# Adding x in PSUM by TensorE, with ScalarE copying back, another split of the high planes, a fifth product buffer and one clamp moved

**Trace summary.** One profiled execution on the slowest core, in us unless ns is written; L12 is line 12 of the kernel. 1 busy time (PEld: TensorE's weight loads), 2 busy tenths in 40 slices (PEclk: granted clock), 3 DMA queues, 4 the chain that ended last, 5 costly groups with the idle time before them and its releaser, 6 DMA issues.

```text
span 1377.5 us, 11560 instructions
## 1 busy us (share of the span) xinstructions
PE 791.0 (57%) x3126; PEld 408.7 (30%) x3126; DVE 1163.9 (84%) x1419; ACT 815.6 (59%) x645; POOL 477.6 (35%) x501
## 2 busy tenths in 40 slices
PE   0666049999136555555507750699980555565554
PEld 0222024444013333333303320344440233333332
DVE  5788189988879998999758881999796999989995
ACT  0442056337368897999603511644472898979993
POOL 2545033040054543454205541320400554435540
PEclk9998569999668999999958985899995799989997
DMA  7029700003143337333930396000033233363354
GB/s 288 0 109 240 195 10 0 0 0 140 79 142 90 103 90 204 102 92 106 322 124 1 146 234 175 0 0 0 1 140 160 81 100 97 107 188 97 96 140 113
DMA packets 21771, 148.40 MB, mean 108 GB/s; under 512 B 5616, under 2 KB 6512, under 8 KB 17648
## 3 DMA queue, kind: packets, MB, share of 16 engines
q1 hardware_dynamic: 11664, 96.02, 22.4%
q0 software_dynamic: 10080, 52.08, 13.2%
HBM read 90.68 MB, written 57.02 MB: 107 GB/s over the span
## 4 chain that ended last, share of the span: by engine, by line
DVE 33%; PE 23%; DMA 20%; issue 14%; ACT 6%; DVEq 2%; POOL 1%; SPq 0%; ACTq 0%; POOLq 0%
PE banks L1216 11%; DVE work L385 10%; DMA work<-factors,where 10%; DMA convolved<-shared 7%; PE banks L1180 5%; PE banks L1252 4%; DVE work L1005 3%; DVE work L1100 3%; PE banks L1229 3%; DVE act_a L1112 3%; DVE shared L992 2%; DVE shared L957 2%; DVE work L1104 2%; ACT shared L759 2%; ACT work L757 2%
## 5 line engine op out<-in xcount | busy, mean ns | idle before, releaser
L385 DVE SCALAR_TENSOR_TENSOR work<-work,weight,shared 128x2016 f32<-128x2016 f32 (+2 forms) x252 | 398.2, 1606 | 41.3 <-POOL work L627 32.7
L614 POOL DMA_INDIRECT work<-factors,where x126 | 252.7, 2005 | 398.7 <-DVE work L385 240.4
L783 ACT ACTIVATE work<-work 128x2016 int16<-128x2016 f32 x168 | 314.9, 1876 | 101.4 <-DVE work L385 101.4
L1252 PE MATMUL banks<-work,by_half 128*128 128x336 f16 x1008 | 191.3, 331 | 293.5 <-DVE work L1100 171.3
L1005 DVE CUSTOM_DVE_ANT_1 work<-shared 128x4418 uint8<-128x4418 f32 (+2 forms) x56 | 265.9, 4804 | 0.1
L787 ACT ACTIVATE work<-work 128x2016 f16<-128x2016 int8 x112 | 210.9, 1883 | 3.6
L1252 PEld LDWEIGHTS banks<-work,by_half 128*128 128x128 f16 x1008 | 92.5, 104 | 386.6 <-DVE work L1100 204.4
L1252 PE MATMUL banks<-work,by 128*128 128x336 f16 x1008 | 185.3, 324 | 0.0
L1216 PE MATMUL banks<-shared,ident 128*128 128x470 f32 x240 | 112.3, 550 | 94.5 <-DVE shared L957 83.9
L1252 PEld LDWEIGHTS banks<-work,by 128*128 128x128 f16 x1008 | 104.4, 104 | 54.4
L567 POOL TENSOR_TENSOR shared<-shared,work 128x512 f32 (+1 forms) x72 | 91.9, 1280 | 75.9 <-DVE work L897 75.9
(11 more groups left out here) (160 smaller groups left out, 978.2 us busy)
## 6 DMA issues: line engine op xcount, KB each, us to landing
factors<-shared SPq DMA_DIRECT2D x8, 2352.0 KB, 7.0
act_a<-convolved SPq DMA_DIRECT2D x6, 2352.0 KB, 14.5
shared<-in_x_dram SPq DMA_DIRECT2D x2, 4608.0 KB, 19.0
convolved<-shared SPq DMA_DIRECT2D x2, 4608.0 KB, 12.9
first_layer<-act_a SPq DMA_DIRECT2D x6, 1008.0 KB, 11.4
out_dram<-act_a SPq DMA_DIRECT2D x6, 1008.0 KB, 11.4
convolved<-shared SPq DMA_DIRECT2D x2, 2560.0 KB, 24.7
convolved<-shared SPq DMA_DIRECT2D x4, 1024.0 KB, 13.3
```

Source lines behind the costliest of these rows:

```text
L385: eng.scalar_tensor_tensor(out=pt[:, m % NBUF, k0:k1 + 1, :], in0=wins, scalar=weight[:, j:j + 1], in1=f, op0=ALU.mult, op1=ALU.mult).then ...
L614: pool.indirect_dma_start(nb[:, n % NSLOT, at:at + size], None, kept[L].rearrange("p (e o) -> (p e) o", o=1), IndirectOffsetOnAxis(where[: ...
L783: act.activation(first.bitcast(I16), pt[:, m % NBUF].rearrange("p k e -> p (k e)"), ACT.Copy, bias=-0.5, scale=2.0).then_inc(s_q, 1)
L1252: ins = pe.matmul(banks[:, 2 * c + h, 0:HB], lhs[:, :], part.bitcast(F16)[:, at:at + HB], start=(K * ki + k == 0 and lhs is by_half), stop ...
```

**Timings so far.**

| | before |
|---|---|
| median of 3 runs | 1377.04 us (1376.99 to 1377.32) |
| the profiled execution: its own time / its span | 1379.26 us / 1377.5 us |
| busy in the span: VectorE / ScalarE / TensorE / GpSimd | 1163.9 / 815.6 / 791.0 / 477.6 us |
| L385, the products, VectorE | 252 times, 398.2 us |
| L783, rounding, ScalarE | 168 times, 314.9 us |
| L787, high planes, ScalarE | 112 times, 210.9 us |
| L670, a copy of 512 f32 columns out of PSUM, ScalarE | 596 ns each |
| VectorE's waits for TensorE at L385, 391 to 688 us (loop of the first layer) | 4.7 us in 7 waits |
| VectorE's waits for GpSimd's tiles there | 11.1 us in 3 waits, longest 5.4 us |

**Reference program.**

```python
# feature = group-normalised x; 16 groups g of Cg = 4 channels, 9 shifts of a 3x3 window, 94 x 94 positions
slices = [feature[:, :, ki:ki + Hm, kj:kj + Wm] for ki in range(3) for kj in range(3)]
patches = stack(slices, axis=2)
motif = patches.reshape(B, G, Cg * 9, L).reshape(B, G, 9, Cg, L)
d2 = squared distances of the 4 rows of each motif;  nn_idx = argmin(d2, axis=-1)
u_max = max(nn_idx);  c_max = sum(nn_idx == u_max)
motif_nn = take_along_axis(motif, u_max, axis=3)
term = floor(motif * motif_nn * c_max / Cg)
out_ser = motif * batch_mask + term                    # batch_mask: 0 for the first image, else 1
out[..., ki:ki + Hm, kj:kj + Wm] += ser2[..., k]        # folded back over the 9 shifts
x = x + out
```

**Patch.**

- The sum in PSUM gets x and the offset by TensorE: behind the last item of a channel come four matmuls of constants against ones (they take `OFFSET` off) and two of the identity against x in float32. ScalarE then copies the sum over x, in place of VectorE's addition.
- The items whose high plane ScalarE makes are the six odd ones of twelve; before they were eight. VectorE makes the other six.
- The product buffers are five, used in turn over chunks (`(t * ITEMS + m) % NBUF`), and the loops over chunks on VectorE, ScalarE and TensorE are written out.
- The last channel's clamp stands behind the logic; `kept` is laid out by channel, so that the first fetches read only the channels already stored.

```diff
-NBUF = 4
+NBUF = 5
+LESS = (4624.0, 5780.0)
+assert P * sum(LESS) == OFFSET
...
-HIGH_ACT = [m for m in range(ITEMS) if m % K != K - 1]
+HIGH_ACT = [m for m in range(ITEMS) if m % 2]
...
-                    sp.dma_start(kept[L][:, c * FA:(c + 1) * FA], shared[:, c * FA:(c + 1) * FA]).then_inc(s_kept[c], 16)
+                    sp.dma_start(kept[L][c], shared[:, c * FA:(c + 1) * FA]).then_inc(s_kept[c], 16)
...
-                                            kept[L].rearrange("p (e o) -> (p e) o", o=1),
+                                            kept[L][0:LAST_C[j] + 1].rearrange("c p (e o) -> (c p e) o", o=1),
...
@@ ScalarE
+                def summed(t, c):
+
+                    act.wait_ge(s_pe, t * ITEMS + (ITEMS * NCH * L + CRED_PE + K * (c + 1)))
+                    rows = act_a[:, bass.ds(t * CW + c * FA, CW)].rearrange("p (h e) -> p h e", h=2)
+                    act.activation(rows, banks[:, 2 * c:2 * c + 2, 0:HB], ACT.Copy).then_inc(s_xadd, 1)
+
+                def chunk(t, first_chunk):
                     for m in range(ITEMS):
+                        c, rest = divmod(m - LAG - 4, K)
+                        if rest == 0 and (c >= 0 or not first_chunk):
+                            summed(t if c >= 0 else t - 1, c % CG)
...
-                with act.Fori(0, NCH) as t:
-                    chunk(t)
+                for t in range(NCH):
+                    chunk(t, t == 0)
+                summed(NCH - 1, CG - 2)
+                summed(NCH - 1, CG - 1)
@@ VectorE
-                for c in range(len(CLAMP_AT), CG):
-                    clamp(c)
-                dve.wait_ge(s_clamp, CG * (L + 1))
...
                 dve.wait_ge(s_w, L + 1)
+                for c in range(len(CLAMP_AT), CG):
+                    clamp(c)
+                dve.wait_ge(s_clamp, CG * (L + 1))
...
-                def onto_x(t, c):
-                    dve.wait_ge(s_pe, t * ITEMS + (ITEMS * NCH * L + CRED_PE + K * (c + 1)))
...
-                    dve.scalar_tensor_tensor(out=rows, in0=banks[:, 2 * c:2 * c + 2, 0:HB], scalar=-OFFSET, in1=rows,
-                                             op0=ALU.add, op1=ALU.add).then_inc(s_xadd, 1)
...
-                chunk(0, True)
-                with dve.Fori(1, NCH) as t:
-                    chunk(t, False)
+                for t in range(NCH):
+                    chunk(t, t == 0)
@@ TensorE
+                        if ki == K - 1:
+                            for n in range(len(LESS)):
+                                for h in range(2):
+                                    pe.matmul(banks[:, 2 * c + h, 0:HB], less[:, n, :], ones[:, :], start=False, stop=False)
+                            for h in range(2):
+                                rows = act_a[:, bass.ds(t * CW + c * FA + h * HB, HB)]
+                                ins = pe.matmul(banks[:, 2 * c + h, 0:HB], ident[:, :], rows, start=False, stop=True)
                         ins.then_inc(s_pe, 1)
...
-                with pe.Fori(0, NCH) as t:
+                for t in range(NCH):
                     chunk(t)
```

More of the change, by code:

```diff
@@ L176, in offset @@
     c, ki, kj = elem(i)
-    return float(c * FA + ki * W + kj)
+    return float(c * P * FA + ki * W + kj)
 PARTS_OUT = [((NCR, 0, H * W, ((0, 0, FA), (1, 0, FA))),),
@@ L293, in build @@
         by_128 = sb("by_128", [P, P], F16)
+        less = sb("less", [P, len(LESS), P], F16)
+        ones = sb("ones", [P, HB], F16)
         cover = sb("cover", [P, 5, 3])
@@ L384, in product, with halves_of @@
             f = shared[:, bass.ds(t * CW + (m // K) * FA, CW)].unsqueeze(1).to_broadcast([P, cnt, CW])
-            eng.scalar_tensor_tensor(out=pt[:, m % NBUF, k0:k1 + 1, :], in0=wins, scalar=weight[:, j:j + 1], in1=f,
+            eng.scalar_tensor_tensor(out=pt[:, (t * ITEMS + m) % NBUF, k0:k1 + 1, :], in0=wins, scalar=weight[:, j:j + 1], in1=f,
                                      op0=ALU.mult, op1=ALU.mult).then_inc(s_p, 1)
-        def halves_of(m):
-            return [pt[:, m % NBUF].rearrange("p k e -> p (k e)")[:, n * K * CW // 2:(n + 1) * K * CW // 2]
+        def halves_of(t, m):
+            return [pt[:, (t * ITEMS + m) % NBUF].rearrange("p k e -> p (k e)")[:, n * K * CW // 2:(n + 1) * K * CW // 2]
                     for n in range(2)]
@@ L516, in _ @@
             pool.memset(eps[:, :], EPS)
+            pool.memset(ones[:, :], 1.0)
+            for n, value in enumerate(LESS):
+                pool.memset(less[:, n, :], -value)
             for half in range(HALVES):
@@ L529, in _ @@
                 pool.memset(steps[:, 2, j:j + 1], third)
-            link(pool.iota(where[:, :], [[CW, NCH], [0, NJ]], base=-EDGE * W, channel_multiplier=CG * FA))
+            link(pool.iota(where[:, :], [[CW, NCH], [0, NJ]], base=-EDGE * W, channel_multiplier=FA))
             link(pool.iota(first_image[:, :], [[0, 1]], base=0, channel_multiplier=1))
-            link(pool.iota(where[:, 0:NJ], [[0, NJ]], base=0, channel_multiplier=CG * FA))
+            link(pool.iota(where[:, 0:NJ], [[0, NJ]], base=0, channel_multiplier=FA))
             pool.affine_select(out=ident[:, :], in_=ident[:, :], compare_op=ALU.not_equal, fill=1.0, base=0,
@@ L777, in _ @@
                     sign(c)
-                def chunk(t):
+                def summed(t, c):
[3 more added lines that the diff above has]
+                def chunk(t, first_chunk):
                     for m in range(ITEMS):
-                        first, second = halves_of(m)
+                        c, rest = divmod(m - LAG - 4, K)
+                        if rest == 0 and (c >= 0 or not first_chunk):
+                            summed(t if c >= 0 else t - 1, c % CG)
+                        first, second = halves_of(t, m)
                         products_done(act, t, L, LAST_OF_M[m])
-                        act.activation(first.bitcast(I16), pt[:, m % NBUF].rearrange("p k e -> p (k e)"), ACT.Copy,
+                        act.activation(first.bitcast(I16), pt[:, (t * ITEMS + m) % NBUF].rearrange("p k e -> p (k e)"), ACT.Copy,
                                        bias=-0.5, scale=2.0).then_inc(s_q, 1)
@@ L1093, in _ @@
                 dve.wait_ge(s_w, L + 1)
+                for c in range(len(CLAMP_AT), CG):
+                    clamp(c)
+                dve.wait_ge(s_clamp, CG * (L + 1))
                 def floors(t, m):
-                    first, second = (part.bitcast(U16) for part in halves_of(m))
+                    first, second = (part.bitcast(U16) for part in halves_of(t, m))
                     if m in HIGH_ACT:
@@ L1105, in floors @@
                             .then_inc(s_fl, 1)
-                def onto_x(t, c):
-                    dve.wait_ge(s_pe, t * ITEMS + (ITEMS * NCH * L + CRED_PE + K * (c + 1)))
-                    rows = act_a[:, :].rearrange("p (c e) -> p c e", c=CG)[:, c, bass.ds(t * CW, CW)]\
-                        .rearrange("p (h e) -> p h e", h=2)
-                    dve.scalar_tensor_tensor(out=rows, in0=banks[:, 2 * c:2 * c + 2, 0:HB], scalar=-OFFSET, in1=rows,
-                                             op0=ALU.add, op1=ALU.add).then_inc(s_xadd, 1)
                 def finish(t, m, first):
@@ L1118, in finish @@
                         floors(t if m >= LAG else t - 1, (m - LAG) % ITEMS)
-                    c, rest = divmod(m - LAG - 4, K)
-                    if rest == 0 and (c >= 0 or not first):
-                        onto_x(t if c >= 0 else t - 1, c % CG)
                 def chunk(t, first):
@@ L1131, in _ @@
                 dve.wait_ge(s_xterm, CRED_TERM + TERMS * (L + 1))
-                chunk(0, True)
-                with dve.Fori(1, NCH) as t:
-                    chunk(t, False)
+                for t in range(NCH):
+                    chunk(t, t == 0)
                 for m in range(ITEMS - LAG, ITEMS):
                     floors(NCH - 1, m)
-                onto_x(NCH - 1, CG - 2)
-                onto_x(NCH - 1, CG - 1)
                 dve.wait_ge(s_xadd, CRED_XADD + CG * NCH * (L + 1))
@@ L1253, in chunk @@
                                                     start=(K * ki + k == 0 and lhs is by_half),
-                                                    stop=(K * ki + k == KK - 1 and lhs is by_128))
+                                                    stop=False)
+                        if ki == K - 1:
[5 more added lines that the diff above has]
+                                ins = pe.matmul(banks[:, 2 * c + h, 0:HB], ident[:, :], rows, start=False, stop=True)
                         ins.then_inc(s_pe, 1)
-                with pe.Fori(0, NCH) as t:
+                for t in range(NCH):
                     chunk(t)
@@ L1277 @@
     between = nc.dram_tensor("first_layer", (B, C, H, W), F32).ap()
-    kept = [nc.dram_tensor(f"factors_{n}", (P, CG * FA), F32).ap() for n in range(2)]
+    kept = [nc.dram_tensor(f"factors_{n}", (CG, P, FA), F32).ap() for n in range(2)]
     build(nc, ap["x"], [ap["L0_conv_kernel_w"], ap["L2_conv_kernel_w"]],
```

**Outcome.** Change in run time: -2.7%.

The changed kernel takes 1339.4 us (median of 4 runs, 1338.68 to 1339.66) against 1377.01 us; the ratio is 0.9726, with a 95% interval of 0.9709 to 0.9743. The profiled execution took 1339.66 us, its span is 1337.8 us, 39.7 us shorter than the span before.

What follows compares the result with a forecast made beforehand. VectorE was taken as the limit of both chunk loops, busy 59.82 of 60 us. The terms summed as 1377 - 25 - 3 - 18 + 2 = 1333; with fetches having to keep up, 1335 us was predicted, range 1322 to 1354.

Steps and rivals of the forecast that it cites:

- The main cause: In both layers' chunk loops, VectorE loses four additions and gains two plane passes: 1.8 us less per chunk, 25 us in all.
- The fifth buffer: In both loops, it takes away most of VectorE's waits for TensorE, which has room for 24 more matmuls: 3 us.
- The moved clamp: Ahead of each layer's loop, logic before clamp starts the first product some 9 us earlier: 18 us in all.
- ScalarE: In the chunk loops, it loses two 1.88 us passes, gains four 0.7 us copies, gets about 1 us shorter, stays second.
- The ends of the layers: At each layer's end, four matmuls of constants and two of x precede the last copy: +1 us per layer.
- The feared slower end: In the loops, fetches and ScalarE's copies hold VectorE up once per item, written-out loops cost instruction loading: 1385 us; slower 0.03.

**Why the prediction was right, and where its terms were not.**

The forecast was 1335 us with a range of 1322 to 1354; 1339.4 us were measured. Its main reason held, and two of its terms were off in opposite directions, so that the closeness of the total is partly luck: from the same events in both traces, VectorE's shorter list of work is worth 23 us (forecast 25), the waits for TensorE 8.6 (3), the entries into the loops 9.1 (18), and the ends of the layers cost 2.4 (2); some 1 us more is shorter waits for tiles, of 39.7 us between the two spans.

**The main cause.** The two loops go at VectorE's pace (40.00 of 40 us busy), and the change takes four additions of 0.77 us off VectorE per chunk and gives it two plane passes (each makes one byte plane of an item) of 0.6 us. With VectorE's additions alone put back the kernel took 1379.57 us, a chunk 41.3 us for 38.2. Those 40 us are roughly what the additions cost in the changed kernel, and not their share of the gain, since VectorE keeps the two added plane passes there, 17 us in all. Less these, the figures leave 23 us of the gain for the additions and passes together, the largest part of it. It is not all: the moved clamp alone, in the kernel before with its additions, brought 11.1 us. The forecast took 1.8 us per chunk and 25 us in all; counted in the traces it is 11.6 us per layer, 23 us.

**The fifth buffer: the mis-sized step.** The forecast gave it 3 us, as a remedy for waits of VectorE for TensorE that the kernel before showed, and said that TensorE "has the room". Already those waits were worth 8.6 us (4.7 in the first loop, 3.9 in the second), and all went. More than that, the step took TensorE's busy share for its answer time, the time from when it may start on an item to when it hands the buffer back. For an item with the additions TensorE needs 1.9 us more, and with four buffers VectorE wanted its buffer back before that: with the buffers alone set back to four the kernel took 1380.65 us, with 28 waits of up to 0.95 us for TensorE in the second layer. With four buffers, then, the additions' move is no gain at all: the kernel before with only the clamp moved took 1365.73 us. The buffer alone was not tried in the kernel before; with the additions back on VectorE and five buffers, VectorE's products had no wait for TensorE.

**The moved clamp: the step that was too large.** The forecast gave 9 us per layer for an earlier first product. In the second layer the first product did come 8.1 us earlier after the last sign, but the second tile then came late, VectorE stood 4.16 us where it had stood 0.48, and 4.4 us were left (4.7 in the first layer). The forecast priced the first fetch and not the second. That one runs beside the clamp and took 4.69 us where it had taken 0.95; GpSimd finishes the first tile only behind it, and so the first product stood 1.51 us. Its transfer then travels together with the last channel's 2.35 MB store, issued just when the clamp ends. Holding that store back took the 4.16 us wait away but put waits elsewhere, and the kernel took 1341.27 us. The clamp's move alone, made in the kernel before, brought 11.1 us. In the other direction, undone in the kernel after, it cost 20 us, of which about 10 are longer waits around the stores in the first layer; why those came in that kernel is not settled. A slip in the forecast's working had no weight: it put the places at 1052.9 us, while its own rows give 1047.9 + 4.3 = 1052.2.

**ScalarE.** The forecast had it 1 us shorter per chunk and second behind VectorE. Its copies took 0.71 us, and it is busy 37.5 of 40 us. With eight high planes instead of six it was the limit (39.71 of 40 us), but the kernel took only 1344.76 us. So taking two high planes off ScalarE is worth about 5 us.

**The ends of the layers.** The forecast added 1 us in each. In the second layer it is 2.1 us: in the trace the six extra matmuls of each of the last two channels stand in TensorE's queue ahead of the last copy. In the first layer it is nearly nothing (0.3 us): the load of the seam row (the row of x where the two halves of the image meet) takes 4.53 us instead of 7.05, and the stores that end the layer come at the same distance from the last product. Why that load is shorter is not shown.

The seam's load in the chain of waits, kernel before, and then kernel after (start, duration, what):

```profile
687.06 0.87 DVE act_a L1112
687.94 7.05 DMA work<-act_a
...
698.09 2.00 DMA first_layer<-act_a
```
```profile
666.55 1.14 PE banks L1264 x4
667.72 0.74 ACT act_a L790
668.48 4.53 DMA work<-act_a
...
676.45 1.99 DMA first_layer<-act_a
```

From the last product to that store it is 19.34 us before and 19.32 after.

**The feared slower end**, 1385 us by fetches and ScalarE's copies that hold VectorE up once per item, did not come: the fetches kept up (0.0 us idle ahead of the products in the steady stretch), and the written-out loops raised the instruction packets from 27 to 51 but added no wait that the trace shows on VectorE.

**What to carry to other kernels.**

When work goes from a full engine to one with a low busy share, compare not the share but the answer time: when the other engine hands the buffer back, against when the full one wants it; a buffer more can decide over the whole gain. When work at the entry of a loop is reordered, price the second and third transfer too, and look for the large store that the reordering sets beside them. Two engines within a few per cent of each other can share out work roughly: stalls for another cause let the slower one catch up, and too much on it costs less than its sum.

**What the hardware showed that I had not expected.**

The length of a fetch by GpSimd depends on what VectorE does. With the clamp ahead of the fetches, VectorE was idle beside the first two of a layer, and they took 1.06 and 0.95 us (kernel before, second layer):

```profile
1062.50 1.06 POOL L614 DMA_INDIRECT work<-factors,where  x1 [75.64 <-DVE where L1088]
1063.86 0.95 POOL L614 DMA_INDIRECT work<-factors,where  x1 [0.30 <-issue]
```

In the kernel after, the first fetch began 0.17 us ahead of the clamp and took 1.06 us again, while the second, begun while the clamp ran, took 4.69 us; it ended 0.8 us after the clamp did (1037.32 and 1036.50). With the clamp alone put back, the second fetch was at 0.95 us again, so it is the clamp that lengthens it. Fetches in the loop end in step with VectorE as well. Timelines of GpSimd and of VectorE, kernel after:

```profile
1058.31 2.19 POOL L621 DMA_INDIRECT work<-factors,where  x1 [3.51 <-DVE work L389]
...
1065.72 1.15 POOL L621 DMA_INDIRECT work<-factors,where  x1 [1.23 <-DVE work L389]
```
```profile
1059.00 0.68 DVE L1118 TENSOR_SCALAR work<-work 128x2016 uint16<-128x2016 uint16 x1
1059.59 2.44 DVE L389 SCALAR_TENSOR_TENSOR work<-work,weight,shared 128x1344 f32<-128x1344 f32 x2
...
1065.37 0.68 DVE L1118 TENSOR_SCALAR work<-work 128x2016 uint16<-128x2016 uint16 x1
1065.96 2.31 DVE L389 SCALAR_TENSOR_TENSOR work<-work,weight,shared 128x2016 f32<-128x2016 f32 x1
```

They end at 1060.50 and 1066.87, each 0.91 us after VectorE went from a plane pass to a product (1059.59 and 1065.96), whenever they had begun. The Trainium skill, page "SBUF — State Buffer", section "SBUF: two separate sides", says that GpSimd cannot write the descriptors of its DMAs while VectorE has a two-port operation under way; by that rule, the trace agrees for the plane passes, if they are such operations (2016 elements in 0.67 us, where a product of 2016 takes 2.31), and the long fetch beside the clamp, whose inputs are both in SBUF, fits that page's other rule, on two SBUF inputs against a GpSimd operation that reads SBUF, if the fetch reads there. The products have two inputs in SBUF too, and a fetch begun at 1038.36 us beside the first two of them, with no plane pass near, took 2.80 us. Which access of the fetch is held up is not shown.

The second surprise is how much the meeting of stores and fetches varies: the waits for tiles around the two bursts of a layer came to 10.3, 12.6 and 20.3 us in the first layer of three kernels: the changed one, the one with eight high planes on ScalarE, and the one with the clamp put back. The last two each differ from the first in that alone.
